# Three DRAM scratch tables of a graph-network kernel are laid out in four parts of 32 rows with a row of padding after each

### What does this kernel compute?

```python
# relational convolution, two rounds
comp = x[src] * rel_emb[l][ridx]
agg_f = segment_sum(comp * norm * fmask, dst)
agg_b = segment_sum(comp * norm * bmask, dst)
...
# graph attention, three rounds (8 heads, 32, 32 and 16 channels a head)
logits = leaky_relu(al_s[src] + al_d[dst], 0.2)
e = exp(logits - segment_max(logits, dst)[dst])
out = segment_sum(e[:, :, None] * xw[src], dst) / segment_sum(e, dst)
...
# dot-product attention
score = exp(clip(sum(K[src] * Q[dst] * (edge_attr @ WE + bE)) / sqrt(d), -5, 5))
wV = segment_sum(V[src] * score, dst)
```

### What was edited?

The three tables get a leading axis of four parts with 32 rows of data and one row of padding each. Every load and store of them goes through `quarters`, which drops the padding; the padding keeps the DRAM side of the DMA from being merged back into one axis of 128, so its slowest axis has size 4. Bytes and row length of each transfer stay the same, and so does every instruction of the computing engines.

```diff
+QUARTERS = 4
...
-        m.edge_hots = dram("edge_hots", [P, STEPS, BATCH * P], BF16)
-        m.dst_hots = dram("dst_hots", [P, STEPS, BATCH * P], BF16)
-        m.next_rows = dram("next_rows", [P, STEPS, BATCH * DIM])
+        m.edge_hots = dram("edge_hots", [QUARTERS, P // QUARTERS + 1, STEPS, BATCH * P], BF16)
+        m.dst_hots = dram("dst_hots", [QUARTERS, P // QUARTERS + 1, STEPS, BATCH * P], BF16)
+        m.next_rows = dram("next_rows", [QUARTERS, P // QUARTERS + 1, STEPS, BATCH * DIM])
...
+def quarters(table, n):
+
+    return table[:, 0:P // QUARTERS, n.step(), :]
...
-            sp.dma_start(self.half[q][:, :, :].rearrange("p b e -> p (b e)").unsqueeze(1), self.m.edge_hots[:, n.step(), :])\
+            sp.dma_start(self.half[q][:, :, :].rearrange("p b e -> p (b e)").unsqueeze(1), quarters(self.m.edge_hots, n))\
...
-                    sp.dma_start(m.edge_hots[:, n.step(), :], half[n.q][:, :, :].rearrange("p b e -> p (b e)").unsqueeze(1))\
+                    sp.dma_start(quarters(m.edge_hots, n), half[n.q][:, :, :].rearrange("p b e -> p (b e)").unsqueeze(1))\
...
-                    sp.dma_start(m.dst_hots[:, n.step(), :], dhot[q][:, :].unsqueeze(1)).then_inc(dhot_out[q], 16)
+                    sp.dma_start(quarters(m.dst_hots, n), dhot[q][:, :].unsqueeze(1)).then_inc(dhot_out[q], 16)
...
-                    sp.dma_start(m.next_rows[:, n.step(), :], coming[q][:, :, :].rearrange("p b d -> p (b d)").unsqueeze(1))\
+                    sp.dma_start(quarters(m.next_rows, n), coming[q][:, :, :].rearrange("p b d -> p (b d)").unsqueeze(1))\
```

More of the change, by code:

```diff
@@ L885, in load_rows @@
                     sp.wait_ge(comp_made, n.total(1, 1))
-                    sp.dma_start(coming[q][:, :, :].rearrange("p b d -> p (b d)").unsqueeze(1), m.next_rows[:, n.step(), :])\
+                    sp.dma_start(coming[q][:, :, :].rearrange("p b d -> p (b d)").unsqueeze(1), quarters(m.next_rows, n))\
                       .then_inc(rel_in[q], 16)
@@ L1751, in load_dhot @@
                     sp.wait_ge(dst_rows, n.total(1, 1))
-                    sp.dma_start(dhot[q][:, :].unsqueeze(1), m.dst_hots[:, n.step(), :]).then_inc(dhot_in[q], 16)
+                    sp.dma_start(dhot[q][:, :].unsqueeze(1), quarters(m.dst_hots, n)).then_inc(dhot_in[q], 16)
                 def load_hots(n):
```

### What does the profiler show before the change?

How to read it: one execution, slowest core, us unless ns; L and a number is a source line. 1 busy time by engine, 2 the same in 40 slices (tenths; PEclk the granted TensorE clock), 3 DMA queues, 4 the chain that set the end, 5 groups by cost and what they waited for, 6 DMA issues and landing times. The chain is left out here.

```text
span 8051.0 us, 125410 instructions
## 1 busy us (share of the span) xinstructions
PE 4751.8 (59%) x34986; PEld 3956.1 (49%) x34987; DVE 3853.8 (48%) x11738; ACT 1873.3 (23%) x4889; POOL 5535.3 (69%) x5840
## 2 busy tenths in 40 slices
PE   2545554333356565557777767777666666566665
PEld 2544443333344444445555545555455555456665
DVE  5444432222232111147777757777566666444444
ACT  1433331111112222222222232222222222111111
POOL 3777766777737777737777557777377777277776
PEclk8777775555567777768788877888755555666666
DMA  4666653333323333335555455555344444254553
GB/s 124 199 192 193 194 146 78 78 79 80 79 58 94 92 92 92 83 99 168 167 167 167 120 151 167 170 167 168 94 115 115 117 115 114 72 131 131 131 132 100
DMA packets 730164, 1012.27 MB, mean 126 GB/s; under 512 B 358264, under 2 KB 399289, under 8 KB 729753
## 3 DMA queue, kind: packets, MB, share of 16 engines
q1 hardware_dynamic: 516328, 550.62, 22.9%
q0 software_dynamic: 213552, 458.86, 22.7%
HBM read 912.10 MB, written 96.87 MB: 125 GB/s over the span
## 5 line engine op out<-in xcount | busy, mean ns | idle before, releaser
L750 POOL DMA_INDIRECT gat_rows<-xw_table,gat_index x2496 | 2358.7, 945 | 1083.8 <-issue 723.3
L1982 PE MATMUL bank<-gat_msg_s,gat_hot 128*128 128x264 f32 (+1 forms) x4992 | 1607.6, 484 | 189.0 <-DVE acc L1904 134.8
L1982 PEld LDWEIGHTS bank<-gat_msg_s,gat_hot 128*128 128x128 f32 x4992 | 1161.2, 273 | 464.5 <-DVE acc L1904 208.9
L750 POOL DMA_INDIRECT att_rows<-pre_table,att_index x832 | 785.2, 944 | 377.0 <-issue 245.4
L799 PE MATMUL bank<-gcn_msg_s,gcn_hot 128*128 128x128 f32 x3328 | 637.4, 370 | 676.1 <-DVE acc L809 652.9
L750 POOL DMA_INDIRECT msg_rows<-pre_table,msg_index x832 | 786.4, 945 | 351.1 <-issue 252.0
L750 POOL DMA_INDIRECT gcn_rows<-in_x,gcn_index x832 | 809.0, 972 | 299.4 <-issue 249.0
L750 POOL DMA_INDIRECT gcn_rows<-x_table,gcn_index x832 | 787.9, 947 | 313.2 <-issue 253.2
L799 PEld LDWEIGHTS bank<-gcn_msg_s,gcn_hot 128*128 128x128 f32 x3328 | 606.4, 281 | 704.3 <-DVE acc L809 566.8
L990 PE MATMUL bank<-gcn_rel,gcn_rhot 100*128 100x128 f32 x1664 | 312.5, 365 | 540.9 <-DVE gcn_rhot L936 540.7
L1883 DVE TENSOR_TENSOR gat_msg_s<-gat_rows,bank 128x2112 f32<-128x2112 f32 (+1 forms) x312 | 623.0, 1997 | 6.8 <-ACT bank L1792 0.6
(11 more groups left out here) (304 smaller groups left out, 8570.5 us busy)
## 6 DMA issues: line engine op xcount, KB each, us to landing
gat_hot_half<-edge_hots SPq DMA_DIRECT2D x312, 256.0 KB
gat_dhot<-dst_hots SPq DMA_DIRECT2D x312, 256.0 KB
gcn_dst<-dst_rows SPq DMA_DIRECT2D x104, 512.0 KB, 7.6
gcn_ids<-rel_rows SPq DMA_DIRECT2D x104, 400.0 KB
gat_rows<-xw_table,gat_index POOLq DMA_INDIRECT x2496
edge_hots<-gcn_hot_half SPq DMA_DIRECT2D x104, 256.0 KB, 6.7
dst_hots<-gcn_dhot SPq DMA_DIRECT2D x104, 256.0 KB, 3.2
next_rows<-gcn_coming SPq DMA_DIRECT2D x104, 256.0 KB
```

The source lines that it names most:

```text
L750: pool.indirect_dma_start(self.rows[n.q][:, j, :], None, self.table, bass.IndirectOffsetOnAxis(ap=self.index[n.q][:, j:j + 1], axis=0))\
L1982: ins = pe.matmul(bank_of(n, g)[:, 0:wide], hot[n.q][:, j, :], msg[q][:, j, :], start=j == n.groups[g].start, stop=j == n.groups[g].stop - 1)
```

### What were the times without the change?

| what | before |
|---|---|
| median of 3 runs | 8046.15 us |
| profiled execution, time and span | 8052.71 us, 8051.0 us |
| busy: TensorE, VectorE, ScalarE, GpSimd | 4751.8, 3853.8, 1873.3, 5535.3 us |
| SyncE's DMA queue (q1) | 516328 packets, 550.62 MB, 22.9% of 16 engines |
| GpSimd's DMA queue (q0) | 213552 packets, 458.86 MB, 22.7% of 16 engines |
| SyncE's DMAs a step of the first pass | `edge_hots`, `dst_hots`, `next_rows` stored, 256 KB each; `dst_rows` 512 KB and `rel_rows` 400 KB loaded |
| SyncE's DMAs a step of graph attention | `edge_hots` and `dst_hots` loaded, 256 KB each; `run_rows` 32 KB |

### What did the forecast say?

GpSimd's gathers were taken to set every pass's pace, until four filled DMA engines slowed the first pass: 8046 + 490 (first pass) + 60 (later passes), about 8600 us, range 8040 to 8850; chance of slower by over 0.2%: 0.73.

### Did it help?

The kernel now needs 2.5% more time.

| what | before | after |
|---|---|---|
| median of 8 runs each, same chip | 8045.3 us (8038.77 to 8053.42) | 8251.03 us (8226.66 to 8255.5) |
| ratio, 95% interval | | 1.0248 (1.0235 to 1.0261) |
| profiled execution, time and span | 8052.71 us, 8051.0 us | 8225.74 us, 8224.0 us |
| SyncE's queue: packets, MB | 516328, 550.62 | 498856, 550.55 |
| landing of the 512 KB `dst_rows` load | 7.6 us | 11.9 us |

The kernel is 206 us slower. All executions are fast ones, but after the change they fall into two groups, 8225.74 to 8228.42 us and 8250.3 to 8255.5 (with one at 8239.69): the profiled one is of the shorter group and accounts for 173 us of the loss.

The account below looks back on a forecast made before the run.

Parts of the forecast that it names:

- Nothing to win: Every pass: GpSimd's gathers set the pace, the change removes no gather or issue time, so no gain; faster by over 0.2%: 0.07.
- The same four engines fill up: First pass: SyncE's transfers share four engines at about 18 GB/s, 14.9 us a step against 10.2, +490 us.
- The stores hold up the reuse of the tiles: First pass: late-landing stores delay tile reuse, so the pass goes at the engines' pace, 4.7 us x 104 = +490 us.
- +60 us for all the later passes: Graph attention 10.8 against 9.9 us a step, last pass 10.5, second below; cut to +60 us for probably faster 2 KB packets.
- Engines in rotation, 8046 us: Rival, all passes: successive transfers rotate over engines, each lasts a few microseconds longer, GpSimd keeps pace; within 0.2%: 0.20.
- other way to 8046 us: Rival, all passes: one engine has room beyond 18 GB/s, so GpSimd keeps its pace; within 0.2%: 0.20.

### Why the forecast had the direction and missed the size

**Main cause, shown.** In this kernel a transfer whose DRAM side has a slowest axis of four runs on four DMA engines (12 packets fewer for each of the 1456 transfers), and all such transfers take the same four, from SyncE's queue and from ScalarE's alike. In the first pass each of the four then has to move 280 KB a step, which takes 11.36 us at 25.2 GB/s in the step measured (about 11.3 us in the mean) where GpSimd's gathers had set a step of about 10.2 us. That costs 81 us inside the pass and 18 us behind it. The same layout with 16 parts took 1.0005 times the time before (0.9996 to 1.0015), so padding and addresses cost nothing. With two parts the kernel took 10267.83 us, 2202 over the one before, where 2200 had been worked out from that rate (the single passes missed by 16 to 95 us, in both directions). With three tables in four parts, but the relation rows stored through ScalarE's queue, the first pass stayed slow (1149.2 us against 1061.4 before); with those rows in 16 parts it was as fast as before, 1057.0 us from ScalarE's queue and 1055.6 from SyncE's, the other two tables still in four.

**"Nothing to win": right.** GpSimd's gathers set the pace of every pass at 1.25 us each, and they are issued at the same pace after the change. No stage of any of the kernels with fewer engines got faster by it.

**"The same four engines fill up": right, and 490 us were too many.** The step that failed is the rate of one engine. The forecast took 18 GB/s from stretches in which the mean share was 0.96 at 280 GB/s or 0.67 at 193 GB/s, as if the share were use of capacity, and worked out 14.9 us for a step that took 11.36 us. Filled engines moved 25.2 to 25.5 GB/s, in steps with four parts and with two. The share is made of the time for which packets are under way, and at 193 GB/s, 12.1 GB/s an engine, it read 0.67 where the rate of a full engine makes 0.48. A smaller error went the other way: the forecast spread all other transfers over 16 engines, 265 KB for each of the four, while `rel_rows` runs on ten, which makes 280. At 25.3 GB/s the forecast's own 265 KB would have given 10.7 us a step, +55 us for the first pass; 280 KB give 11.3 us, 1.1 us x 104 = +120 us; measured were 99, as the lead of the rings hid the first steps. The Trainium skill ("DMA: Bandwidth & Descriptors", section "Where 436 GB/s comes from") gives 435.2 GB/s for the sixteen ports, which makes an estimate of 27.2 GB/s for each; the runs stay 6 to 7% below that. With this estimate the first pass would have come out at 10.5 us a step, +36 us, too little.

**"The stores hold up the reuse of the tiles": the pace was that of the engines, but the path was another.** The profile shows no computing engine waiting for a store to land. SyncE issues the loads behind the stores, two of the three stores' issues now last 3.2 and 3.8 us where they took 0.72 and 0.33, and ScalarE waits for the late `dst_rows` load (688.8 us, 96 times) before it makes the next index tile for GpSimd.

**"+60 us for all the later passes": near in sum, for another reason.** Measured were +75 us in graph attention and nothing in the second, the message and the last pass. The forecast had the four engines over full in graph attention, and took most of that back by a guess. They aren't full: 198 KB in the 10.3 us that a step took (809 gathers in 1040 us) are 19.7 GB/s. That the guess came near is luck. The loss there falls at certain steps. In the first two attention passes GpSimd has 44 pauses of over half a microsecond, 74 us beyond the usual 0.30 us. They come with each turn of eight steps, the unit in which the kernel's loop is written, at its third and fourth step; with eight parts there were 28 of them, 28 us; with 16 parts two, 2 us. The timeline after the change around one turn (the last bracket is the idle time before a gather; the VectorE product works on the gathered rows of four steps earlier, in the same place of the ring):

```profile
5231.81 2.35 DVE L1889 TENSOR_TENSOR gat_msg_s<-gat_rows,bank 128x2112 f32<-128x2112 f32 x1
5231.82 0.95 POOL L756 DMA_INDIRECT gat_rows<-xw_table,gat_index  x1 [0.30 <-issue]
5234.93 0.94 POOL L756 DMA_INDIRECT gat_rows<-xw_table,gat_index  x1 [2.17 <-issue]
...
5243.68 0.95 POOL L756 DMA_INDIRECT gat_rows<-xw_table,gat_index  x1 [0.30 <-issue]
5245.48 0.94 POOL L756 DMA_INDIRECT gat_rows<-xw_table,gat_index  x1 [0.85 <-issue]
```

The rows of the gathers name no releaser ("issue"), but the times do. 36 of the 44 pauses stand before the first gather of a step, and every one of them ends 0.78 us after the end of that product (here 5234.16 to 5234.93); with two parts, where the profile names the product as what GpSimd waited for (844.7 us), the distance is the same 0.78 us. So GpSimd waits until its place in the ring is free. The product is late for one thing because the gathers land late: in the second attention pass the last rows of a step landed 2.8 us after the start of its last gather with 16 parts, 3.4 us with eight, 3.9 us with the edge table alone in four, and 5.3 us after the change (means of steps 17 to 100). ScalarE's waits for them in the first two passes, from 3540 to 5800 us before and from 3637 to 5980 us after (waiter, waited for, us in total, times, longest):

```profile
ACT gat_al_s L1780 <- DMA gat_rows<-xw_table,gat_index: 94.7, 43, 9.3
ACT gat_al_s L1786 <- DMA gat_rows<-xw_table,gat_index: 119.8, 79, 8.0
```

For the steps whose places are waited for, the product ends about 5 us later after the last gather of its step than with 16 parts (medians); 1.5 to 2.7 us of that are the landing, and what makes the rest, between landing and product, stays open. So do the eight pauses before the second gather of a step, 13 of the 74 us, and the difference between the profiled loss (173 us) and that of the medians (206 us). The more the shared engines carry beside the gathers, the more the pauses cost: with one of the two one-hot tables on four engines the kernel lost 33 or 42 us, with both 74 us.

**"Engines in rotation, 8046 us": ruled out.** Engines that take turns would not fill, and with the tables in two parts the kernel took 10267.83 us; and the relation rows moved to ScalarE's queue left the first pass at 1149.2 us, while the same rows over 16 engines brought it to 1057.0. The forecast's other way to 8046 us, room beyond 18 GB/s in an engine, was there, but 25 GB/s are not enough for 280 KB in 10.2 us. Which four of the sixteen they are, no row shows. The Trainium skill ("DMA: Bandwidth & Descriptors", section "Why a DMA increments its semaphore by 16 and not by 1") says the lowest-numbered ones, for transfers that SyncE or ScalarE issue; that two queues met on the same engines agrees with it.

### What carries over to other kernels?

Add up the bytes for each DMA engine and step, over all queues, and not over the sixteen together: here a transfer on four engines put a quarter of its bytes on each, always on the same ones, and the most loaded engines set the pace once they needed longer than the step, at a mean share of 0.55. Take the rate of an engine from a stretch in which it is known to be full (here 25 GB/s), since the share of busy packets understated what was left. DMA instructions of SyncE that lasted 2.4 to 3.8 us instead of 0.33 to 0.72 were the sign in the trace: the engines behind the queue were full, and the loads issued after them came late. The sign can be missing on a second queue: ScalarE's issues to the same full engines took 0.55 to 0.56 us. And a load that stays short of full can still cost time, where gathers on the same engines land later and a ring of tiles has no lead left.

### What did the runs show of the hardware that was not expected?

- The same few DMA engines moved 24.7 to 25.5 GB/s each when full, with 2 KB rows, on two and on four engines, and 23.6 GB/s where short rows of edge attributes went beside. Taken for use of capacity, the share of busy packets had made 18 GB/s of it.
- In a kernel held up by two full engines the mean share of the sixteen read 0.22 to 0.41.
- A DMA to 100 partitions ran on ten engines: 37.9 small packets a step, of which the other transfers account for 28.
- One more dimension in a DMA's access pattern made its issue on SyncE 0.21 us longer (332 to 547 ns, on 16 engines both), at no cost in time.
- Load that doesn't fill an engine cost time too: +31 us at 13.9 GB/s per loaded engine in graph attention, through pauses of GpSimd that come with the turn of eight steps. Gathers landed 2.8 us after the start of the last one of a step with 102 KB per engine and step, 3.4 us with 134 and 5.3 us with 198 on the loaded ones.
- The second pass took 1040.2 us before and 1043.8 after on one chip, and 1051.6 to 1062.5 in six of the other kernels, the one with 16 parts among them (1058.9), but 1046.9 in another with four. Nothing above rests on it, and it was not looked into.
